# Splitting the row sums of a cross attention: GpSimd folds 77 terms to 39, VectorE sums the rest

### Which function is being tuned?

```python
scores = qk / math.sqrt(dk)                       # (b, 16, 128, 77)
mean_sim = scores.mean(axis=(-2, -1))
max_sim = scores.max(axis=-1).mean(axis=-1)
probs = jax.nn.softmax(scores, axis=-1)
entropy_proxy = jnp.var(probs, axis=-1, ddof=1).mean(axis=-1)
feats = jnp.stack([mean_sim, max_sim, entropy_proxy], axis=-1)
hidden = gelu(_linear(feats, w1, b1)); hidden = gelu(_linear(hidden, w2, b2))
t = jnp.exp(jnp.clip(_linear(hidden, w3, b3), LOG_T_MIN, LOG_T_MAX))[..., None]
attn = jax.nn.softmax(qk / (2.0 * t), axis=-1)
out = jnp.einsum('bhqk,bhkd->bhqd', attn, V)
```

### What does the change do?

After squaring, GpSimd waits for its own square, and then adds the last 38 of each head's 77 squares onto the first 38, in place, and the same for the exponentials. Element 38, the middle one, stays as it is, so 39 terms are left per head. VectorE then sums 39 terms per head instead of 77, the squares first, each sum after its own fold. The buffers, the order list and all other steps are the same.

```diff
+        FOLD = S // 2
...
+            folded = t.count("folded")
...
                         pool.tensor_tensor(e1sq[n % 2][:, :, :], e1[n % 2][:, :, :], e1[n % 2][:, :, :], ALU.mult).then_inc(e1sq_ready.sem, 1)
+                        pool.wait_ge(e1sq_ready.sem, n + 1)
+                        squares = e1sq[n % 2]
+                        pool.tensor_tensor(squares[:, :, 0:FOLD], squares[:, :, 0:FOLD], squares[:, :, S - FOLD:S], ALU.add).then_inc(folded.sem, 1)
+                        terms = e1[n % 2]
+                        pool.tensor_tensor(terms[:, :, 0:FOLD], terms[:, :, 0:FOLD], terms[:, :, S - FOLD:S], ALU.add).then_inc(folded.sem, 1)
...
-                        dve.wait_ge(e1_ready.sem, n + 1)
-                        v.tensor_reduce(z1[:, n % GB, :], e1[n % 2][:, :, :], AX.X, ALU.add)
-                        dve.wait_ge(e1sq_ready.sem, n + 1)
-                        v.tensor_reduce(s2[:, n % GB, :], e1sq[n % 2][:, :, :], AX.X, ALU.add).then_inc(sums_ready.sem, 1)
+                        dve.wait_ge(folded.sem, 2 * n + 1)
+                        v.tensor_reduce(s2[:, n % GB, :], e1sq[n % 2][:, :, 0:S - FOLD], AX.X, ALU.add)
+                        dve.wait_ge(folded.sem, 2 * n + 2)
+                        v.tensor_reduce(z1[:, n % GB, :], e1[n % 2][:, :, 0:S - FOLD], AX.X, ALU.add).then_inc(sums_ready.sem, 1)
```

### What did one profiled run look like?

The page is one execution under the profiler, slowest core; times in us unless marked ns, Lnnn a source line. Parts: engine busy times, 40 slices in busy tenths (PEclk is TensorE's granted clock), DMA queues, the critical chain, the costliest instruction groups (busy, mean ns, idle before and its releaser), DMA issues. The chain is left out here.

```text
span 1805.0 us, 28890 instructions
## 1 busy us (share of the span) xinstructions
PE 1614.2 (89%) x10524; PEld 952.5 (53%) x10524; DVE 1260.7 (70%) x1701; ACT 1204.4 (67%) x2569; POOL 482.5 (27%) x402
## 2 busy tenths in 40 slices
PE   5999999999999985888888798999999999699975
PEld 2344444444443432666665644766776767366654
DVE  1877777776777769888824655666666667588854
ACT  3778878777887763788883266566656666377754
POOL 2111011111101115766740001222222223255530
PEclk9999999999999995899997589999999999799997
DMA  4000001000000003000000000000000000000001
GB/s 134 1 12 1 0 6 25 1 0 0 0 1 0 1 1 77 8 5 9 2 2 1 1 1 1 1 1 1 1 1 1 1 1 2 8 9 9 2 1 47
DMA packets 30529, 16.99 MB, mean 9 GB/s; under 512 B 8545, under 2 KB 29246, under 8 KB 30398
## 3 DMA queue, kind: packets, MB, share of 16 engines
q1 hardware_dynamic: 27710, 10.52, 2.3%
q10 hardware_dynamic: 2688, 4.72, 0.7%
HBM read 13.14 MB, written 2.10 MB: 8 GB/s over the span
## 5 line engine op out<-in xcount | busy, mean ns | idle before, releaser
L2254 POOL TENSOR_TENSOR self_probs<-self_probs,self_rz 128x1024 f32<-128x1024 f32 x64 | 121.4, 1897 | 450.5 <-DVE self_rz L2285 450.5
L558 POOL TENSOR_SCALAR gru_decay<-gru_zgate 128x512 f32<-128x512 f32 x96 | 75.5, 787 | 564.5 <-ACT gru_zgate L509 538.5
L2229 ACT ACTIVATE self_probs<-self_scores,self_neg 128x128 f32<-128x128 f32 x512 | 179.7, 381 | 20.7 <-DVE self_neg L2280 20.7
L417 PE MATMUL gru_gate<-gru_xn,gru_whg 128*128 128x512 f32 x384 | 182.6, 598 | 3.5 <-DVE gru_xn L605 3.5
L421 PE MATMUL gru_hid<-gru_xn,gru_whg 128*128 128x512 f32 x384 | 181.3, 595 | 0.0
L1387 ACT ACTIVATE x_pt<-x_turned 77x512 f32<-77x512 f32 x256 | 137.7, 586 | 62.0 <-PE x_turned L1284 60.8
L429 PE MATMUL gru_out<-gru_y,gru_wo 128*128 128x512 f32 x384 | 178.1, 599 | 0.7 <-DVE gru_y L635 0.7
L1284 PE MATMUL x_turned<-const_ident,x_probs 128*77 128x128 f32 x1024 | 144.8, 286 | 23.4 <-POOL x_probs L1436 12.9
L1284 PEld LDWEIGHTS x_turned<-const_ident,x_probs 128*77 128x77 f32 x1024 | 117.4, 152 | 74.8 <-POOL x_probs L1436 28.1
L630 DVE SCALAR_TENSOR_TENSOR gru_ghid<-gru_hid,gru_half_c,gru_sighid 128x512 f32<-128x512 f32 x96 | 71.8, 748 | 109.1 <-ACT gru_sighid L510 109.0
L417 PEld LDWEIGHTS gru_gate<-gru_xn,gru_whg 128*128 128x128 f32 x384 | 72.7, 191 | 94.9 <-issue 94.3
(11 more groups left out here) (440 smaller groups left out, 3496.2 us busy)
## 6 DMA issues: line engine op xcount, KB each, us to landing
gru_whg<-in_L_attn_Whg ACTq DMA_DIRECT2D x4, 768.0 KB, 8.6
x0e_ctx_in<-in_ctx SPq DMA_DIRECT2D x16, 154.0 KB
gru_xin<-in_x SPq DMA_DIRECT2D x8, 256.0 KB, 2.8
out<-moe_y SPq DMA_DIRECT2D x8, 256.0 KB
gru_wo<-in_L_attn_Wo ACTq DMA_DIRECT2D x4, 384.0 KB, 9.8
selfe_raw<-in_L_attn_Wq SPq DMA_DIRECT2D x1, 512.0 KB, 4.5
selfe_raw<-in_L_attn_Wk SPq DMA_DIRECT2D x1, 512.0 KB, 5.6
selfe_raw<-in_L_attn_Wv SPq DMA_DIRECT2D x1, 512.0 KB, 6.8
```

What stands on the lines that cost most here:

```text
L417: mm(ps_gate[n % 2][:, :], whg[:, l, k, DI + c * P:DI + (c + 1) * P], xn[u][:, k, :], start=(k == 0), stop=(k == KH - 1))
L2229: last = f(probs[n % 2][:, a, jj, :], ps_s[:, a, jj * T:(jj + 1) * T], ACT.Exp, bias=neg[n % 2][:, a, jj:jj + 1], accum_out=z[n % 2][:, a, ...
L2254: pool.tensor_tensor(probs[n % 2][:, :, :, :], probs[n % 2][:, :, :, :], whole, ALU.mult).then_inc(pn_ready.sem, 1)
```

### How fast was the old version?

| what | before |
|---|---|
| time, median of 3 runs | 1808.71 us (1807.11 to 1822.44) |
| profiled execution, its time | 1806.68 us |
| profiled execution, its span | 1805.0 us |
| exponentials of the changed stage, first and last start | 680.8 and 903.4 us |
| 800 to 840 us: busy PE, VectorE, ScalarE, GpSimd | 33.72, 35.19, 34.37, 27.94 us |
| 840 to 880 us: the same | 33.95, 34.16, 32.33, 29.33 us |
| GpSimd before the squares, idle for the exponential, 700 to 860 us | 38.1 us in 20 waits |
| ScalarE before the exponential, idle for VectorE's difference | 18.6 us in 11 waits |

### What was predicted before the run?

The prediction took GpSimd to become the limit: 9 to 18 us more over about six groups and 1 to 2 us at the end, taken as 13 us on 1808.7, gave 1822 us, with a range of 1812 to 1838 us.

### Faster or slower?

Run time went up by 1.8%.

| what | before | after |
|---|---|---|
| time, median of 4 runs | 1809.53 us | 1842.88 us (1841.3 to 1847.9) |
| ratio, 95% interval | | 1.0185 (1.0149 to 1.0221) |
| span of the profiled execution | 1805.0 us | 1839.6 us |

The change made the kernel 1.85% slower, about 33 us; the two spans differ by 34.6 us.

The account below looks back on a forecast made before the run.

Parts of the forecast that it names:

- GpSimd becoming the limit: In groups of four sequences, GpSimd's work with folds was put at about 31.5 us, above the 30.1 a group took.
- The relief of VectorE: Sums fall from 1.43 to about 0.8 us, 5 us a group; a gain only while VectorE sets the pace.
- The step that failed first: On GpSimd, a fold of 608 elements was put at about 1.2 us, between products of 308 and 1232 elements.
- The second step: With some waits left on GpSimd, a group takes 31.5 to 33 us; about six groups add 9 to 18 us.
- GpSimd's old waits for the exponential: Waits of up to 4.29 us each could stay beside the folds and make the time worse than forecast.
- The third step: At the stage's start, the first seven sequences, without rescaling, stay near 5.7 us each.
- The last term: At the end, the last variance comes later by two folds less the shorter sums, 1 to 2 us.

### Why was the prediction wrong?

It forecast 1822 us with a range of 1812 to 1838, most likely a slowdown within 1%; the time was 1842.88 us, 1.85% slower. That it would be slower, and by GpSimd becoming the limit, was right; the sizes were not.

**The main cause: GpSimd's work.** Per sequence GpSimd took on two folds of 1.48 us. Over six groups of four sequences, with squares, folds and rescaling all running, it is busy 201.14 of 211.88 us, where the kernel before needed 180.34 us for those groups in all and kept GpSimd busy 131.04. GpSimd's work alone is thus 20.8 us longer than the whole stretch was; the other 10.7 us of the 31.5 that it grew are idle time of GpSimd. With the folds made into a buffer that nobody reads, and VectorE summing and waiting just as before the change, the kernel was slower by 1.87% (ratio 1.0187), the whole of the measured loss. With one of the two folds it was slower by 0.48%. That GpSimd and VectorE slow each other's instructions down is not what costs the time: between 700 and 930 us the square took 2.27 us on average where it took 2.24 before (700 to 900 us), and VectorE's difference 1.44 us in both.

**The relief of VectorE was worth almost nothing.** The prediction counted no gain from the 5 us a group that VectorE gives back once GpSimd is the limit. That was right, and even without the folds there is little to have: with VectorE's sums simply cut to 39 terms the kernel was only 0.36% faster (ratio 0.9964), about 6.5 us for 41 us less work of VectorE. In the six groups it gained nothing (181.87 us against 180.34). One profiled execution shows a gain only while the first seven sequences, of which none is rescaled yet, go through: 38.95 us in place of 43.35, a stretch in which VectorE was busy 40.31 us. Nor did GpSimd's squares set the pace before: with them left out, 9 us of work a group, the time did not change (ratio 0.9979, interval 0.9948 to 1.001). Taking the sums' work from VectorE or the squares from GpSimd, each alone, buys nothing in the groups; what holds them at 30 us is on other engines or in the waits between them, and was not taken apart further.

**The step that failed first: the price of a fold.** The prediction drew a line through GpSimd's products of 308 and 1232 elements, 0.70 and 2.24 us, and read 1.2 us for 608. The fold took 1.48. The products of 1232 multiply a tensor with itself or with a broadcast rate, and that of 308 multiplies two broadcasts; a fold reads two full tensors that differ. With the folds' second operand replaced by the first one, or by a broadcast, and the sizes and waits kept, they took 1.20 and 1.21 us. Multiplying in place of adding (1.48), unbroken halves in place of rows of 38 (1.47), and another buffer for the result (1.47) changed nothing. The Trainium skill, GPSIMD Engine Reference, section 3.1, lays the cost of a two-input operation to two reads that share one port, with 4497 ns for 2048 elements measured, 2.2 ns an element. By that figure a fold of 608 would be estimated at 1.33 us, or a little more, as a part of the 4497 ns does not grow with the size: the 1.48 us of the fold is near it. The square of 1232 elements, also an operation with two inputs, took 2.24 us where that figure gives an estimate of 2.7, and for it the measurement decides. By the measured price GpSimd works 33.5 us a group (201.14 over 6), where the prediction had 31.5.

**The second step: the waits that stay.** "31.5 to 33 us a group" left up to 1.5 us of waits on top of a bare sum. The group took 35.3 us: 33.5 of work and 1.8 of idle time. The price alone does not repair the sum: with both folds at 1.2 us, the very price that was forecast, the kernel took 1835.93 us, inside the stated range but near its upper end, and was slower by 1.28% (ratio 1.0128, interval 1.0075 to 1.0181), 23 us, where the prediction had summed 13. GpSimd's work in the six groups was 14.0 us shorter than in the change, but its idle time grew from 10.7 to 21.1 us. With one fold there are 26.8 us of idle time, and still the kernel is 0.48% slower. The fear that GpSimd's old waits for the exponential would stay beside the folds did not come true in the change (5.0 us before 27 squares, 47.3 before 28 in the kernel before); in the main other engines waited more. GpSimd is at once a station on a loop: its rescaling must come before ScalarE's second exponential and TensorE's turns, and TensorE's scores for the next sequence stand behind those in its order; and VectorE takes the maximum of a new sequence only when a rescaling has freed a buffer of differences for it. The groups show both, first of the kernel before (700 to 900 us), then of the changed one (700 to 930 us); the idle time and its releaser stand behind the last bar:

```profile
L1377 ACT ACTIVATE x_probs<-x_probs 128x1232 f32<-128x1232 f32 x24 | 29.3, 1222 | 0.0
L1493 DVE TENSOR_REDUCE x_m<-x_scores 128x16 f32<-128x1232 f32 x27 | 38.5, 1425 | 14.1 <-PE x_scores L1273 14.0
```

```profile
L1379 ACT ACTIVATE x_probs<-x_probs 128x1232 f32<-128x1232 f32 x23 | 28.2, 1227 | 17.9 <-POOL x_probs L1429 17.9
L1500 DVE TENSOR_REDUCE x_m<-x_scores 128x16 f32<-128x1232 f32 x27 | 38.7, 1434 | 31.7 <-PE x_scores L1275 19.5 <-POOL x_probs L1429 12.1
```

ScalarE waited 17.9 us for the rescaling where it had not waited at all, and VectorE 12.1. That a longer GpSimd step delays the others, and that these then keep GpSimd waiting, is read from such waits; no run tested it alone.

One such turn, in the changed kernel, on TensorE (start, duration, instruction, idle before), and the wait of VectorE that follows from it:

```profile
816.26 1.10 PE L1286 MATMUL x_turned<-const_ident,x_probs 128*77 128x128 f32 x8 [1.87 <-ACT x_probs L1379]
...
821.75 1.94 PE L1300 MATMUL x_out<-x_pt,x0e_vpad 77*32 77x128 f32 x32
823.46 1.93 PE L1300 MATMUL x_out<-x_pt,x0e_zpad 77*32 77x128 f32 x32
825.32 1.99 PE L1264 MATMUL x_misc<-x0eh_w,x_cT 128*77 128x128 f32 x8
...
833.31 1.06 PE L1300 MATMUL x_out<-x_pt,x0e_zpad 77*32 77x128 f32 x32
```

```profile
827.35 0.88 DVE L872 TENSOR_TENSOR x0e_vpad<-x_misc,x0e_bv_row 77x128 f32<-77x128 f32 x4 [4.89 <-PE x_misc L1264]
```

TensorE waits 1.87 us for the exponential and then 0.62 and 1.04 us for the two Gelus, so that it works 4.46 of the 8 us from 812 to 820; its granted clock (its clock as a share of full speed) is 0.90 there. From 820 to 829 us, where it is busy without a gap, the granted clock is 0.52, close to the lower of its two levels, 1.2 GHz, and 32 matmuls take 1.93 us in place of 1.06. The matmuls for the values of the next sequences, which start at 825.32, then end late; VectorE waits 4.89 us for them, and its sum of the keys, on which the next group mark waits, comes 1.06 us too late for GpSimd. Over the six groups the granted clock is 0.83, where it was 0.91 before. It was 0.83 with the unused folds and 0.84 with the cheap ones too, and 0.90 with one fold.

**The third step: the first seven sequences.** The prediction said that they stay near 5.7 us each, and put them into the sum at nothing. They went from 43.35 to 48.24 us together: GpSimd, without rescaling but with two folds, needs 0.70 + 2.24 + 2 x 1.48 = 5.9 us a sequence and its small operations, and is busy 41.98 us of the 48.24. That is 4.9 us that the sum did not have. With one fold they took 43.47 us, no longer than before. The last term, 1 to 2 us more at the end, did not show: what follows GpSimd's last group mark (the small product that it makes once a group) is 0.6 us shorter.

The pieces together: 31.5 us in the six groups where 9 to 18 were forecast, 4.9 at the start where none was, and 1.2 and 0.6 us less before and after, which make the 34.6 us between the spans.

What stays open: how much of the added idle time is TensorE's lower clock and how much is the order of the steps. No run held one and changed the other. The executions of the kernel before show only that time and clock go together: of the 32 beside the experiments, the seven with a mean granted clock of 0.939 or more took 1800.5 to 1806.67 us, the 25 others 1805.42 to 1819.71. The one at 0.926, where the changed kernel's lie (0.926 to 0.928), took 1819.71 us, still about 22 us less than the changed kernel's lowest time. Which brings about the other they do not show.

### What carries over to other kernels?

Before work is moved to an engine that looks idle, add up what that engine will have in one period, and compare it with the period itself; here 22 us in 30 looked like room, and 33.5 us did not fit. Then ask for the gain separately: an engine that is busy 87% of the time (VectorE, 157.64 of 180.34 us) can still be worth nothing when relieved, and a run that simply cuts its work shows this before anything is rearranged. Take the price of a moved operation from a row with the same kind of operands, not only the same number of elements, and expect waits on top of the bare sum of an engine that is nearly full: in the profiles here GpSimd, busy 86 to 95% of the six groups, still idled 1.8 to 4.5 us a group.

### What did the runs show of the hardware that was not expected?

A GpSimd operation with two full operands that differ costs more than one that reads a tensor twice or takes a broadcast as second operand: 1.47 to 1.49 us against 1.20 to 1.21 us for 608 elements a partition, added or multiplied, in rows of 38 or unbroken, in place or into another buffer. From one start to the next the two differ as much: 1.44 us (809.46 to 810.90) against 1.16 (681.38 to 682.54 in the run with the cheap operands). The small operations of the kernel before fit this: 0.32 us for 64 elements of two tensors and 0.29 us for 64 elements of two broadcasts. The trade itself was dear: a fold of two full operands costs GpSimd 1.48 us and saves VectorE 0.63 (1.43 less 0.80). The Trainium skill, GPSIMD Engine Reference, section 8, says that VectorE is about twice as fast at elementwise work; no run here made the same fold on VectorE.
